# Query and key weights loaded once and copied threefold on the chip, with a new order of steps

### Which function is being tuned?

```python
def reference(x, ctx, mask, g_xattn, g_ffn, wq, bq, wk, bk, wv, bv, gate_w, expert_bias, w1, w2, w3, sw1, sw2, sw3):
    q, k, v = layernorm(x) @ wq.T + bq, ctx @ wk.T + bk, ctx @ wv.T + bv
    scores = qh @ kh.T / sqrt(8) - 10000 * (1 - mask)       # 16 heads of 8
    x = x + tanh(g_xattn) * softmax(scores) @ vh
    h = layernorm(x)
    logits = h @ gate_w.T
    sel = top_k(logits + expert_bias, 4)
    g = softmax(logits[sel])                                # scattered to 16 experts
    y = swiglu(h, sw1, sw2, sw3) + sum(g[:, e] * swiglu(h, w1[e], w2[e], w3[e]) for e in range(16))
    return x + tanh(g_ffn) * y                              # swiglu: silu(h @ w1.T) * (h @ w3.T) @ w2.T
```

### Which lines change?

The threefold weights `wk3` and `wq3` are no longer read from `pack_a` and `pack_b` (the first 384 columns of each stay in DRAM unread). The plain `wk` comes first on ScalarE's queue, with a semaphore of its own, and VectorE copies it threefold (`wk_thrice`); the plain `wq` comes with the first part of `pack_b`, and ScalarE copies it threefold (`wq_thrice`). In ORDER nearly every step stands at another place; the first lines of the old and the new list are shown, the rest is left out.

```diff
--- before.py
+++ after.py
@@ -66,80 +66,81 @@
 PACK_A = {"wk3": GROUPS * 96, "bk3": GROUPS, "ident": 128}
 PACK_B = {"wq3": GROUPS * 96, "bq3": GROUPS, "head": GH, "tanh_in": 2, "wv": DIM, "bv": DIM, "wq": DIM, "wk": DIM,
           "bq": 1, "bk": 1, "ebias": EXPERTS, "ids": EXPERTS, "gateT": EXPERTS}
-PACK_SPLIT = sum(PACK_B[n] for n in ("wq3", "bq3", "head", "tanh_in", "wv", "bv"))
+
+UNREAD = GROUPS * 96
+PACK_WK = sum(PACK_B[n] for n in ("bq3", "head", "tanh_in", "wv", "bv", "wq"))
 
 
 ORDER = [
-    ("load_ctx", 0), ("load_mask", 0), ("ln1_stats", 0), ("load_x", 0), ("k_fast", 0), ("ln1_scale", 0), ("mask", 0),
-    ("ln1_stats", 1), ("ln1_stats", 2), ("v", 0), ("xT", 0), ("q_fast", 0), ("load_ctx", 1), ("bias_v", 0),
-    ("router", 0, 6), ("v", 1), ("xT", 1), ("v_high", 0), ("w_rest", 0), ("v_rest", 0), ("q_high", 1), ("q_slow", 1),
-    ("k_slow", 1), ("scores", 0), ("w_high", 0), ("load_pack", 0), ("load_x", 1), ("k_high", 1), ("k_slow", 2),
-    ("w_high", 1), ("scores", 1), ("v_high", 1), ("v_rest", 1), ("xT", 2), ("w_rest", 1), ("k_high", 2),
-    ("scores", 2), ("q_high", 2), ("scores", 3), ("ln1_scale", 1), ("q_slow", 2), ("load_x", 2), ("v", 2),
-    ("maxT", 0), ("p_rest", 0), ("load_w", 0), ("load_ctx", 2), ("st", 0), ("st", 1), ("v_sum", 0), ("p_rest", 1),
-    ("v_sum", 1), ("scores", 4), ("scores", 5), ("p_rest", 2), ("st", 2), ("load_pack", 1), ("mask_out", 0),
-    ("load_w", 1), ("scores", 6), ("diag", 0), ("mask_in", 0), ("load_w", 2), ("max_out", 0), ("q_rest", 1),
-    ("ln1_scale", 2), ("scores", 7), ("st", 3), ("k_rest", 1), ("pv", 0), ("maxT", 1), ("max", 0), ("pv", 1),
-    ("pv", 2), ("w_high", 2), ("q_stack", 1), ("pv", 3), ("p_rest", 3), ("x1", 0), ("exp", 0), ("k_stack", 1),
...
+    ("wk_thrice", 0), ("ln1_stats", 0), ("mask", 0), ("ln1_scale", 0), ("ln1_stats", 1), ("ln1_stats", 2),
+    ("k_fast", 0), ("load_ctx", 0), ("xT", 0), ("ln1_scale", 1), ("load_mask", 0), ("wq_thrice", 0), ("q_fast", 0),
+    ("load_x", 0), ("v_rest", 0), ("w_high", 0), ("xT", 1), ("k_high", 1), ("load_x", 1), ("load_x", 2), ("v", 0),
+    ("v", 1), ("load_pack", 0), ("k_slow", 1), ("k_slow", 2), ("q_high", 1), ("bias_v", 0), ("load_w", 0),
+    ("v_high", 0), ("load_ctx", 1), ("q_slow", 1), ("v_rest", 1), ("mask_out", 0), ("scores", 0), ("load_ctx", 2),
+    ("scores", 1), ("load_pack", 1), ("xT", 2), ("mask_in", 0), ("scores", 2), ("scores", 3), ("q_slow", 2),
+    ("diag", 0), ("v_sum", 0), ("load_w", 1), ("load_w", 2), ("v_sum", 1), ("k_rest", 1), ("ln1_scale", 2),
+    ("q_rest", 1), ("maxT", 0), ("k_stack", 1), ("pick", 0), ("w_rest", 0), ("p_rest", 0), ("p_rest", 1),
+    ("p_rest", 2), ("p_rest", 3), ("q_stack", 1), ("w_rest", 1), ("v", 2), ("max_in", 0), ("max", 0), ("max", 1),
+    ("w_high", 1), ("v_high", 1), ("max", 2), ("max", 3), ("neg", 0), ("q_rest", 2), ("x1", 0), ("x1", 1),
+    ("q_high", 2), ("v_sum", 2), ("st", 0), ("st", 1), ("k_high", 2), ("p_rest", 4), ("p_rest", 5), ("max_out", 0),
+    ("k_rest", 2), ("scores", 4), ("st", 2), ("scores", 5), ("scores", 6), ("w_high", 2), ("exp", 0), ("exp", 1),
+    ("diag", 1), ("p_rest", 6), ("st", 3), ("exp", 2), ("scores", 7), ("v_high", 2), ("pv", 0), ("ones", 0),
...
 ]
 
 
@@ -173,15 +174,16 @@
                                   kind="Internal").ap()
 
 
-        pack_a_s, pack_b_s = sb("pack_a_s", list(pack_a.shape)), sb("pack_b_s", list(pack_b.shape))
+        pack_a_s, pack_b_s = (sb(n, [128, p.shape[1] - UNREAD]) for n, p in (("pack_a_s", pack_a), ("pack_b_s", pack_b)))
         const = {}
         for pack, widths in ((pack_a_s, PACK_A), (pack_b_s, PACK_B)):
             at = 0
-            for name, width in widths.items():
+            for name, width in list(widths.items())[1:]:
                 const[name] = pack[:, at:at + width]
                 at += width
-        wk3, bk3, ident = (const[n] for n in PACK_A)
-        wq3, bq3, head, tanh_in, wv, bv, wq, wk, bq, bk, ebias, ids, gateT = (const[n] for n in PACK_B)
+        bk3, ident, bq3, head, tanh_in, wv, bv, wq, wk, bq, bk, ebias, _, gateT = (
+            const[n] for n in [*PACK_A, *PACK_B] if n in const)
+        wk3, wq3 = (sb(n, [128, GROUPS, TERMS, 32]) for n in ("wk3", "wq3"))
         id16 = sb("id16", [128, 128], F16)
         tanh_s, bv_s = sb("tanh_s", [128, 2]), sb("bv_s", [128, DIM])
         mask_s = sb("mask_s", [BATCH, SEQ])
@@ -281,15 +283,15 @@
             return H_RINGS[c][(2 * s + which) % len(H_RINGS[c])]
 
 
-        d_pack_a, d_pack_b, d_pack_c, d_mask, d_mask_scr, d_mask_k = (
-            sem(n) for n in ("d_pack_a", "d_pack_b", "d_pack_c", "d_mask", "d_mask_scr", "d_mask_k"))
+        d_wk, d_pack_a, d_pack_b, d_pack_c, d_mask, d_mask_scr, d_mask_k = (
+            sem(n) for n in ("d_wk", "d_pack_a", "d_pack_b", "d_pack_c", "d_mask", "d_mask_scr", "d_mask_k"))
         d_x, d_ctx, d_out = sems("d_x", len(PROJ)), sems("d_ctx", len(PROJ)), sem("d_out")
         d_w1, d_w3, d_w2 = sems("d_w1_", len(PIECES)), sems("d_w3_", len(PIECES)), sem("d_w2")
         d_q_scr, d_q, d_k_scr, d_k = (sems(n, len(PROJ)) for n in ("d_q_scr", "d_q", "d_k_scr", "d_k"))
         d_max, d_scr = sems("d_max", QUARTERS), sem("d_scr")
         d_gate = sems("d_gate", len(GATE_GROUPS))
-        c_tanh, c_mask, c_id16, c_pick, c_gate, c_bv = (
-            sem(f"c_{n}") for n in ("tanh", "mask", "id16", "pick", "gate", "bv"))
+        c_tanh, c_mask, c_id16, c_pick, c_gate, c_bv, c_wk3, c_wq3 = (
+            sem(f"c_{n}") for n in ("tanh", "mask", "id16", "pick", "gate", "bv", "wk3", "wq3"))
         z_rows, g_s, g_mm, g_b = sem("z_rows"), sem("r_g_s"), sem("r_g_mm"), sem("r_g_b")
         z_stack, z_v, z_ones = sem("z_stack"), sem("z_v"), sem("z_ones")
         w_hi, w_lo = sem("w_hi"), sem("w_lo")
@@ -385,6 +387,10 @@
                 q_diag[SROWS:KROWS, diag_slot(q), :, :, :].rearrange("h b g (a j) s -> h (b g a) (j s)", j=2),
                 maxT_s[:, q, :]).then_inc(d_max[q], 16)
 
+        def threefold(w):
+
+            return w.rearrange("p (g i) -> p g i", g=GROUPS).unsqueeze(2).to_broadcast([128, GROUPS, TERMS, 32])
+
         block = ctx.enter_context(nc.Block())
 
         @block.sync
@@ -406,8 +412,8 @@
                 if step == "load_ctx":
                     load_ctx(n)
                 if step == "load_pack":
-                    at, landed = ((slice(0, PACK_SPLIT), d_pack_b), (slice(PACK_SPLIT, pack_b.shape[1]), d_pack_c))[n]
-                    sp.dma_start(pack_b_s[:, at], pack_b[:, at]).then_inc(landed, 16)
+                    a, b, landed = ((0, PACK_WK, d_pack_b), (PACK_WK + DIM, pack_b.shape[1] - UNREAD, d_pack_c))[n]
+                    sp.dma_start(pack_b_s[:, a:b], pack_b[:, UNREAD + a:UNREAD + b]).then_inc(landed, 16)
                 if step == "load_mask":
                     sp.dma_start(mask_s[:, :], mask).then_inc(d_mask, 16)
                 if step == "load_w":
@@ -526,16 +532,16 @@
             for step, n, *more in schedule():
                 if step == "k_fast":
 
-                    pe.wait_ge(d_pack_a, 16)
+                    pe.wait_ge(c_wk3, 1)
                     pe.wait_ge(d_ctx[0], 16)
                     for g in range(GROUPS):
-                        pe.matmul(take(K_BANKS[g], k3_lo, g + 1)[0:96, 0:width(PROJ[0])], wk3[:, 96 * g:96 * g + 96],
+                        pe.matmul(take(K_BANKS[g], k3_lo, g + 1)[0:96, 0:width(PROJ[0])], wk3[:, g, :, :].rearrange("p r i -> p (r i)"),
                                   ctx_s[:, cols(PROJ[0])], start=True, stop=True).then_inc(k3_mm, 1)
                 if step == "q_fast":
-                    pe.wait_ge(d_pack_b, 16)
+                    pe.wait_ge(c_wq3, 1)
                     pe.wait_ge(xT_c, 1)
                     for g in range(GROUPS):
-                        pe.matmul(take(Q_BANKS[g], q3_lo, g + 1)[0:96, 0:width(PROJ[0])], wq3[:, 96 * g:96 * g + 96],
+                        pe.matmul(take(Q_BANKS[g], q3_lo, g + 1)[0:96, 0:width(PROJ[0])], wq3[:, g, :, :].rearrange("p r i -> p (r i)"),
                                   xnT[:, cols(PROJ[0])], start=True, stop=True).then_inc(q3_mm, 1)
                 if step == "xT":
                     pe.wait_ge(d_pack_a, 16)
@@ -546,12 +552,12 @@
                     last.then_inc(xT_t, 1)
                 if step == "q_slow":
                     pe.wait_ge(xT_c, n + 1)
-                    pe.wait_ge(d_pack_c, 16)
+                    pe.wait_ge(d_pack_b, 16)
                     pe.matmul(take(QUERY_BANK, q_lo, n)[:, 0:width(PROJ[n])], wq, xnT[:, cols(PROJ[n])],
                               start=True, stop=True).then_inc(q_mm, 1)
                 if step == "k_slow":
                     pe.wait_ge(d_ctx[n], 16)
-                    pe.wait_ge(d_pack_c, 16)
+                    pe.wait_ge(d_wk, 16)
                     pe.matmul(take(KEY_BANKS[n], k_lo, n)[:, 0:width(PROJ[n])], wk, ctx_s[:, cols(PROJ[n])],
                               start=True, stop=True).then_inc(k_mm, 1)
                 if step == "v":
```

(88 more changed lines are left out.)

### What did one profiled run look like?

How to read it: one execution, slowest core, us unless ns; L and a number is a source line. 1 busy time by engine, 2 the same in 40 slices (tenths; PEclk the granted TensorE clock), 3 DMA queues, 4 the chain that set the end, 5 groups by cost and what they waited for, 6 DMA issues and landing times.

```text
span 148.6 us, 2623 instructions; the slowest of 8 cores (145.7 to 148.6 us)
## 1 busy us (share of the span) xinstructions
PE 119.5 (80%) x793; PEld 65.8 (44%) x793; DVE 100.6 (68%) x280; ACT 91.2 (61%) x168; POOL 89.6 (60%) x92
## 2 busy tenths in 40 slices
PE   5818494937438558968799999999999999999982
PEld 1315363524415444424444544346545555555541
DVE  0187899877768886887656599884266873596632
ACT  4403485359599959999998836353556577364320
POOL 8815049506679759779899862436468585919300
PEclk9995958685555555599999999999999999999999
DMA  4796701344340000053039100000999600000004
GB/s 105 151 287 158 246 31 45 106 146 134 82 148 4 0 4 0 7 154 152 13 106 406 53 0 4 0 0 9 175 395 299 267 0 0 0 0 2 0 4 141
DMA packets 8591, 14.25 MB, mean 96 GB/s; under 512 B 1114, under 2 KB 6362, under 8 KB 7938
## 3 DMA queue, kind: packets, MB, share of 16 engines
q1 hardware_dynamic: 8434, 13.82, 30.0%
q10 hardware_dynamic: 144, 0.26, 0.9%
HBM read 12.64 MB, written 1.38 MB: 94 GB/s over the span
## 4 chain that ended last, share of the span: by engine, by line
PE 59%; ACT 13%; DVE 12%; DMA 8%; issue 4%; SPq 1%; POOL 0%; ACTq 0%
PE bank L516 10%; PE bank L517 9%; PE bank L518 9%; PE bank L502 6%; DMA pack_b_s<-in_pack_b 5%; DVE row_max L969 3%; PE bank L497 3%; PE bank L499 3%; PE bank L498 3%; DMA q_diag<-maxT_s 3%; ACT q_diag L717 3%; PE bank L577 3%; PE bank L538 2%; DVE xn L819 2%; ACT probs L728 2%
## 5 line engine op out<-in xcount | busy, mean ns | idle before, releaser
L1112 POOL TENSOR_TENSOR silu_g<-silu,gate_b 128x512 f32<-128x512 f32 x32 | 41.1, 1294 | 24.0 <-ACT silu L770 17.6
L770 ACT ACTIVATE silu<-bank 128x512 f32<-128x512 f32 x34 | 20.3, 598 | 12.0 <-PE bank L518 10.1
L516 PE MATMUL bank<-x_h,w_h 128*128 128x512 f16 x68 | 26.2, 385 | 0.3
L518 PE MATMUL bank<-x_l,w_h 128*128 128x512 f16 x68 | 26.0, 383 | 0.0
L517 PE MATMUL bank<-x_h,w_l 128*128 128x512 f16 x68 | 26.0, 382 | 0.0
L1095 POOL TENSOR_TENSOR probs_l<-probs,probs_h 128x512 f16<-128x512 f32 x16 | 18.2, 1159 | 9.2 <-ACT probs_h L730 9.1
L782 ACT ACTIVATE gated_h<-bank 128x512 fp32r<-128x512 f32 x22 | 13.1, 597 | 16.1 <-DVE bank L1022 15.6
L1022 DVE TENSOR_TENSOR bank<-silu_g,bank 128x512 f32<-128x512 f32 x22 | 15.2, 692 | 8.7 <-POOL silu_g L1112 5.2
L1031 DVE TENSOR_TENSOR gated_l<-bank,gated_h 128x512 fp32r<-128x512 f32 x22 | 15.2, 689 | 7.2 <-ACT gated_h L782 6.9
L594 PE MATMUL bank<-q_diag,k_stack 100*64 100x256 f16 x64 | 8.7, 384 | 6.3 <-DMA q_diag<-maxT_s 4.6
L1089 POOL TENSOR_TENSOR w_l<-gate_b,w_h 128x640 f16<-128x640 f32 (+2 forms) x8 | 9.6, 1217 | 6.0 <-ACT w_h L700 5.9
(11 more groups left out here) (132 smaller groups left out, 249.2 us busy)
## 6 DMA issues: line engine op xcount, KB each, us to landing
gate_b<-gate_scr SPq DMA_DIRECT2D x4, 1024.0 KB, 9.5
gate_b<-gate_scr SPq DMA_DIRECT2D x2, 768.0 KB, 9.1
w_s<-in_w2T SPq DMA_DIRECT2D x1, 1088.0 KB, 5.2
gate_b<-in_w1T SPq DMA_DIRECT2D x2, 320.0 KB, 3.9
gate_b<-in_w3T SPq DMA_DIRECT2D x2, 320.0 KB, 4.3
gate_b<-gate_scr SPq DMA_DIRECT2D x1, 512.0 KB, 6.7
out_dram<-x_s SPq DMA_DIRECT2D x4, 128.0 KB, 1.9
q_stack<-q_scr SPq DMA_DIRECT2D x3, 128.0 KB, 3.3
```

The lines of the kernel that those rows point to most:

```text
L516: pe.matmul(dst[:, :], hi[:, w, :], x2_h[:, at], start=True, stop=False)
L518: pe.matmul(dst[:, :], hi[:, w, :], x2_l[:, at], start=False, stop=True).then_inc(done, 1)
L770: act.activation(silu[n % 2][:, :], bank[h_bank(n, 0)][:, :], ACT.Silu).then_inc(f_silu, 1)
L1112: pool.tensor_tensor(silu_g[n % GATING][:, :], silu[n % 2][:, :], gate_b[:, e, :], ALU.mult).then_inc(f_sgate, 1)
```

### How long did it take before?

| what | value |
|---|---|
| time, median of 2 runs | 149.99 us (149.26 to 150.72) |
| the profiled execution, its own time | 150.5 us |
| its span, slowest core (all cores) | 148.6 us (145.7 to 148.6) |
| TensorE busy | 119.5 us, 80% of the span |
| VectorE busy | 100.6 us, 68% |
| ScalarE busy | 91.2 us, 61% |
| GpSimd busy | 89.6 us, 60% |
| chain that ended last | TensorE 59%, ScalarE 13%, VectorE 12%, DMA 8% |

### Did it help?

New time over old: 1.0101, so slower.

| | before | after |
|---|---|---|
| time, median (all runs of both) | 149.51 us (149.22 to 151.56) | 151.11 us (150.49 to 152.00) |
| ratio after to before | | 1.0101, 95% interval 1.0071 to 1.0131 |
| spans of the cores in the profiled run | 145.7 to 148.6 us | 147.3 to 149.2 us |
| mean granted clock of the two dies | 0.864 and 0.860 | 0.832 and 0.837 |

A forecast was written before the change was run, and what follows sets the result against it. The first 20 us were taken as bounded by loads and the chain from layer norm to first scores; 2 us from the start's 1.5 to 2.4 us, plus 0.4 us, gave 147.6 us, range 143.5 to 151.5 us.

The forecast's parts named there:

- Loads: Start: 967 KB queued up to the end of pack_b's first part before and after, so it lands near 10.5 us again.
- Copies: Start: the added threefold copy on ScalarE takes about 0.6 us.
- Gain at the first row maximum: Start: earlier queries and q_diag directly behind them, part coming back, sum to about 1.5 to 2.4 us at the first maxima.
- the normalising of the last four tiles ahead of the maximum: Start: 3.2 us of normalising still stand ahead of the first row maximum, so part of the gain comes back.
- The queries: Start: q_fast, no longer behind v, can start near 11.2 us instead of 12.11 us, 0.9 us gained.
- the same work laid anew: Rest of the kernel: between 30 and 60 us better interleaving may gain or lose a microsecond or two.
- I carry the 2 us through and add 0.4 us.: Rest of the kernel: the start's gain, taken as 2 us, reaches the end, with 0.4 us more gained.
- can't give anything: From 90 us: TensorE is busy 9.85 of 10 us, so no gain is possible there.
- The way to end slower: Attention stage: thinner for TensorE, clock at 0.50 ten microseconds more, costing 3.3 us; about 151.5 us, or 153 without the gain.

### Why was the prediction wrong?

The main cause of the slowdown is the granted clock of TensorE. In the kernel before it rises from half (1.2 GHz) to full (2.4 GHz) between 60 and 64 us on all cores. In the changed kernel the new order of steps leaves TensorE waiting 0.25 us at 60 us, 0.3 us at 64 us and 1.1 to 1.7 us at 66 us, and the clock rises only between 64 and 72 us on six cores; the two that had it by 60 and 64 us lost it again near 67 us, after 1.7 us of idling, and had it back before 71 us. Between 60 and 70 us TensorE went from 1.5 us ahead of the kernel before to 2.3 us behind it. The kernel before has waits of the same size, but not there. On its core 0 TensorE is busy without a break from 60 us until the clock has risen, and waits again only behind that (busy us of TensorE first, clock third from the end):

```profile
59.00:60.00 1.00, 0.75 (x8) 0.31 (x6) 0.96 (x3) 1.00 (x2) 1.00 (x2) 0.50 0.07 16
62.00:63.00 1.00, 1.00 (x18) 0.66 (x15) 0.51 (x2) 0.99 (x3) 1.00 (x2) 0.62 0.00 0
66.00:67.00 1.00, 0.22 (x5) 0.00 (x0) 0.90 (x4) 0.96 (x2) 0.87 (x1) 1.00 0.95 383
```

Six matmuls whose result nobody reads, put into the waits of the changed kernel, brought the clock back between 58 and 66 us, its mean over all timed executions from 0.845 to 0.860 (0.861 in the kernel before), and the time from 1.0101 to 1.0028 of the kernel before. The Trainium skill, page "TensorE: Matmul & The Clock Gate", section "What's actually happening", says that "the default state is throttled, and activity releases the throttle"; by that rule the added work should bring the clock back earlier, and the runs agree. The waits alone don't settle the moment: three cores with the same waits at 60 and 64 us had full clock at 65 us and kept it. The six matmuls gave back 1.1 of the 1.5 us by which the kernel became slower, and in this kernel alone: put into two kernels with other orders, with and without, they raised the mean clock too, but the time went from 1.0143 to 1.0119 and from 1.030 to 1.0379, neither clear of the noise.

The second share is idle time of TensorE between 80 and 120 us: 0.8 to 1.8 us in the changed kernel, 0.28 us before, where it waits for remainders that VectorE now makes in pairs after two products, behind a part of the router. Other kernels with more such idle time took longer, by about half of it or more. By that the share is an estimated 0.4 to 0.8 us (0.78 us more idle time in the median core). It is worked out, not shown by a removal; the kernels meant to remove it made more of it.

Point by point:

- Loads. The prediction counted 967 KB ahead of the end of the first part of pack_b in both kernels and expected it at 10.5 us again. That 10.55 us was of the core whose load came last. The medians are 8.7 us before and 8.4 us after, so as good as unchanged, as forecast; what went is the spread, 7.6 to 10.5 us before and 8.2 to 9.0 us after. Why it went wasn't tested.
- Copies. About 0.6 us was expected for the one on ScalarE; it took 0.52 us, and the one on VectorE 0.71 us. With copies and loads changed alone, in the old order, the kernel took 0.9995 of the time (0.9962 to 1.0028). As forecast they cost nothing; they also gave nothing.
- Gain at the first row maximum. Expected 1.5 to 2.4 us, measured 2.9 us in the median core and 4.5 us on the cores of the two pages. The term that was mis-sized is the normalising of the last four tiles ahead of the maximum, taken as 3.2 us in both kernels; it took 1.10 us after, with GpSimd idle beside it. The queries came 0.4 us earlier in the median core (2.0 us on those of the pages) instead of 0.9.
- The rest of the kernel was called the same work laid anew, worth a microsecond or two either way, and then: "I carry the 2 us through and add 0.4 us." This is the step that failed, and not because a lead can't be carried. Within one order it is: in the kernel before, and with the copies alone, a core takes 115.7 to 116.1 us from its first exponential to its end, though the first exponentials lie up to 3.5 us apart. But in the new order this rest takes 120.4 us in the median core (119.2 to 121.4) instead of 115.9: a term put at a gain of 0.4 us was a loss of 4.5 us, more than the 2.9 us won. Up to 50 us the lead was nearly whole (2.5 us in TensorE's work). By 60 us it was 1.5 us, and between 60 and 70 us, where the clock came late, that and more was lost. Part of this is the router of the first chunk, whose last link TensorE waits for at 66 us: it ended at 67.3 us in the median core, 1.3 us later than before (66.0 us), although `q_diag` of quarter 2 still started 2.3 us earlier (36.1 instead of 38.4 us). So the loss of 4.5 us is located (1.0 us of lead between 50 and 60 us, 3.8 us up to 70 us, the rest behind 80 us), but the six matmuls took away only 1.1 us of it. What took the lead between 50 and 60 us, and how much of the 3.8 us is order and how much is clock, stays open.
- The full stretch from 90 us "can't give anything". True, but it can take: between 90 and 100 us TensorE was busy 9.25 to 9.29 us on the cores instead of 9.85.
- The way to end slower was named: a thinner attention stage that keeps the clock at 0.50. The clock was indeed the largest share that an experiment could give back. But the stage wasn't thinner: from 50 to 60 us TensorE was busy 7.8 us before and 7.9 us after in the median core; the prediction's 6.56 us was the lowest core. Short waits at the end of the stage put the rise off. Its price, 3.3 us for ten microseconds, is of the right order: the changed kernel lost 3.8 us between 60 and 70 us.

The time, 151.11 us, lies in the range of 143.5 to 151.5 us, but the direction was wrong. That it is still inside is in part luck: the start won more than was counted (2.9 instead of 2 us), and this hid a part of what the rest lost.
